# Two attention layers: a new order of the step on all engines

## What was changed

The list FULL_STEP has another order: three query products instead of two before the first turns, all turns of the probabilities ahead of the second value product, three value products together, and the turns of the input between the output products. The tables say anew at which use scores, shifts, exponents, sums, statistics and norms stand, with other ones for layer 1 (`final`); a table entry can hold several groups, and `placed` moves an entry to the next use that a step has. ScalarE's copy of the turns 4 to 7 now waits outright for the value product that last read their slot. The wait before the first query product follows the place of the last input turn.

```diff
@@ -1,5 +1,5 @@
 import math
-from collections import namedtuple
+from collections import defaultdict, namedtuple
 from contextlib import ExitStack
 
 import concourse.bass as bass
@@ -316,9 +316,9 @@
     res_loaded = [sem(f"{name}res_loaded{n}") for n in range(2)]
 
     QT, TURN, PV, XT, OUT = "qt", "turn", "pv", "xt", "out"
-    FULL_STEP = [(QT, 0), (QT, 1), (TURN, 0), (TURN, 1), (QT, 2), (TURN, 2), (TURN, 3), (PV, 0),
-                 (QT, 3), (TURN, 4), (TURN, 5), (PV, 1), (TURN, 6), (TURN, 7), (PV, 2),
-                 (XT, 0), (XT, 1), (PV, 3), (XT, 2), (XT, 3), (OUT, 0), (OUT, 1), (OUT, 2), (OUT, 3)]
+    FULL_STEP = [(QT, 0), (QT, 1), (QT, 2), (TURN, 0), (TURN, 1), (QT, 3), (TURN, 2), (TURN, 3), (PV, 0),
+                 (TURN, 4), (TURN, 5), (TURN, 6), (TURN, 7), (PV, 1), (PV, 2), (PV, 3), (XT, 0), (XT, 1),
+                 (OUT, 0), (XT, 2), (OUT, 1), (XT, 3), (OUT, 2), (OUT, 3)]
     NO_XT_STEP = [use for use in FULL_STEP if use[0] != XT]
     LAST_STEP = [use for use in NO_XT_STEP if use[0] != QT]
     OPENING = [(XT, i) for i in range(4)] + [(QT, i) for i in range(4)] + [(XT, i) for i in range(4)]
@@ -328,13 +328,30 @@
 
 
 
-    PRODUCED = {(TURN, 6): 0, (XT, 0): 1, (OUT, 0): 2, (OUT, 1): 3}
-    SCORES = {(PV, 2): 0, (PV, 3): 1, (OUT, 0): 2, (OUT, 2): 3}
-    EXPONENT = {(PV, 3): 0, (OUT, 0): 1, (OUT, 2): 2}
-    SUM = {(PV, 3): 0, (OUT, 0): 1, (OUT, 2): 2}
-    STATS = {(QT, 0): 0, (QT, 1): 1, (TURN, 1): 2, (QT, 2): 3}
-    NORM = {(TURN, 6): 0, (TURN, 7): 1, (PV, 2): 2, (XT, 0): 3}
-    LAST_NORM = {(TURN, 2): 0, (TURN, 3): 1, (PV, 0): 2, (TURN, 4): 3}
+    PRODUCED = {(TURN, 5): (0,), (PV, 2): (1,), (XT, 0): (2, 3)}
+    LAST_NORM = {(QT, 3): (0,), (PV, 0): (1,), (TURN, 5): (2,), (TURN, 6): (3,)}
+    if final:
+        SCORES = {(TURN, 5): (0,), (PV, 1): (1,), (XT, 0): (2,), (OUT, 1): (3,)}
+        EXPONENT = {(PV, 1): (0,), (XT, 1): (1,), (OUT, 2): (2,)}
+        SUM = {(PV, 2): (0,), (OUT, 1): (1,), (OUT, 2): (2, 3)}
+        STATS = {(QT, 0): (0,), (QT, 1): (1,), (TURN, 0): (2,), (TURN, 1): (3,)}
+        NORM = {(TURN, 6): (0,), (PV, 1): (1,), (PV, 3): (2,), (XT, 0): (3,)}
+    else:
+        SCORES = {(TURN, 5): (0,), (PV, 1): (1,), (XT, 0): (2,), (OUT, 2): (3,)}
+        EXPONENT = {(XT, 0): (0,), (XT, 1): (1,), (OUT, 2): (2,)}
+        SUM = {(XT, 0): (0,), (OUT, 0): (1,), (OUT, 1): (2,), (OUT, 3): (3,)}
+        STATS = {(QT, 0): (0, 1), (QT, 1): (2,), (QT, 2): (3,)}
+        NORM = {(TURN, 5): (0,), (TURN, 6): (1,), (PV, 3): (2, 3)}
+    MEAN, SHIFT = (TURN, 1), (TURN, 3)
+
+    def placed(table, plan):
+
+        found = defaultdict(tuple)
+        for use, groups in table.items():
+            at = FULL_STEP.index(use)
+            found[next(x for x in FULL_STEP[at:] if x in plan)] += groups
+        return found
+
     PEELED = 2
     LOOP_END = NT - 2
 
@@ -586,13 +603,16 @@
                 exponent(0, 0, i)
 
         def step(s):
+            exponents, last_norms = placed(EXPONENT, s.plan), placed(LAST_NORM, s.plan)
             for k, (kind, a) in enumerate(s.plan):
-                if s.has_v and (kind, a) in EXPONENT:
-                    exponent(s.u + 1, 1 - s.par, EXPONENT[kind, a])
-                if final and s.has_last and (kind, a) in LAST_NORM:
-                    last_norm(s.u - 1, 1 - s.par, LAST_NORM[kind, a])
-                if s.has_w and (kind, a) in NORM:
-                    norm(s.u + 2, s.par, [NORM[kind, a]])
+                for i in exponents[kind, a] if s.has_v else ():
+                    exponent(s.u + 1, 1 - s.par, i)
+                for i in last_norms[kind, a] if final and s.has_last else ():
+                    last_norm(s.u - 1, 1 - s.par, i)
+                if s.has_w:
+                    norm(s.u + 2, s.par, NORM.get((kind, a), ()))
+                if kind == TURN and a >= 4:
+                    act.wait_ge(full, s.after((PV, (a - 4) // 2)))
                 if kind != OUT:
                     hi_half(kind, a, s.use, k)
             if s.has_v:
@@ -727,26 +747,25 @@
 
         def step(s):
             v_par, hi = 1 - s.par, s.hi
+            shifts, sums = placed(SCORES, s.plan), placed(SUM, s.plan)
             for k, (kind, a) in enumerate(s.plan):
-                if s.has_v and (kind, a) in SCORES:
-                    softmax_shift(s.u + 1, v_par, s.pair + s.par, SCORES[kind, a])
+                for i in shifts[kind, a] if s.has_v else ():
+                    softmax_shift(s.u + 1, v_par, s.pair + s.par, i)
                 if kind == OUT:
                     residual(s, a, k)
                 else:
                     hi = hi + 1
                     lo_half(kind, a, k, hi)
-                if s.has_w and (kind, a) == (TURN, 5):
+                if s.has_w and (kind, a) == SHIFT:
                     norm_shift(s.u + 2)
-                if s.has_v and (kind, a) in SUM:
-                    softmax_sum(s.u + 1, v_par, SUM[kind, a])
-                if s.has_w and (kind, a) in STATS:
-                    group_stats(s.u + 2, s.par, s.pair + 2, STATS[kind, a])
-                if s.has_w and (kind, a) == (TURN, 3):
+                for i in sums[kind, a] if s.has_v else ():
+                    softmax_sum(s.u + 1, v_par, i)
+                for i in STATS.get((kind, a), ()) if s.has_w else ():
+                    group_stats(s.u + 2, s.par, s.pair + 2, i)
+                if s.has_w and (kind, a) == MEAN:
                     norm_mean(s.u + 2)
                 if final and kind == OUT and a > 0:
                     last_stats(s, a - 1)
-            if s.has_v:
-                softmax_sum(s.u + 1, v_par, SUB - 1)
             if final:
                 last_stats(s, SUB - 1)
                 last_mean(s)
@@ -799,15 +818,14 @@
                 scores(0, 0, i, i >= 2)
 
         def step(s):
+            produced = placed(PRODUCED, s.plan)
             for k, (kind, a) in enumerate(s.plan):
                 if (kind, a) == (QT, 0):
-
-                    pe.wait_ge(free, N_OPEN if isinstance(s.u, int) and s.u == 0 else s.use - 4)
-                before = PRODUCED if final and s.has_w else SCORES
-                if s.has_v and (kind, a) in before:
-                    if before[kind, a] == 0:
+                    pe.wait_ge(free, N_OPEN if isinstance(s.u, int) and s.u == 0 else s.use - 2)
+                for i in produced[kind, a] if s.has_v else ():
+                    if i == 0:
                         pe.wait_ge(free, s.after((QT, 3)))
-                    scores(s.u + 1, 1 - s.par, before[kind, a], True)
+                    scores(s.u + 1, 1 - s.par, i, True)
                 if (kind, a) == (TURN, 0):
                     pe.wait_ge(prob_ready, SUB * (s.u + 1))
                     if s.par == 0:
```

## The program it belongs to

```python
x = x + tanh(g_xattn[0]) * xattn0(layernorm(x), ctx)   # 16 heads of 32, 64 keys, causal mask
x = x + tanh(g_ffn[0])   * ffn0(layernorm(x))          # one of two experts by token, and a shared one
x = x + tanh(g_xattn[1]) * xattn1(layernorm(x), ctx)   # no mask, biases on q, k, v and the output
x = x + tanh(g_ffn[1])   * (layernorm(layernorm(x)) * ln_g + ln_b)   # see below

def xattn(h, ctx):
    q, k, v = h @ Wq, ctx @ Wk, ctx @ Wv               # per head
    p = softmax(q @ k.T * HD ** -0.5)
    return (p @ v) @ Wo
```

## Where the time went without the edit

| | |
|---|---|
| time, median of 3 runs | 2345.39 us (2345.31 to 2346.07) |
| profiled execution, its own time | 2343.53 us |
| its span | 2341.6 us |
| busy: TensorE (PE) | 2156.4 us, 92% |
| busy: VectorE (DVE) | 1025.7 us, 44% |
| busy: ScalarE (ACT) | 904.7 us, 39% |
| busy: GpSimd (POOL) | 899.0 us, 38% |
| mean granted TensorE clock | 0.97 |

### One profiled run, no edit

How to read it: one execution, slowest core, us unless ns; L and a number is a source line. 1 busy time by engine, 2 the same in 40 slices (tenths; PEclk the granted TensorE clock), 3 DMA queues, 4 the chain that set the end, 5 groups by cost and what they waited for, 6 DMA issues and landing times.

```text
span 2341.6 us, 28869 instructions
## 1 busy us (share of the span) xinstructions
PE 2156.4 (92%) x10308; PEld 1800.7 (77%) x10308; DVE 1025.7 (44%) x1695; ACT 904.7 (39%) x1341; POOL 899.0 (38%) x761
## 2 busy tenths in 40 slices
PE   4799998999999999997899999999999985899995
PEld 3688887788888888886688888888888874678874
DVE  4688886432332332331222222222222125789885
ACT  3444534332222222231444444444444433354442
POOL 1222122510000000005465675675675652376685
PEclk8899999999999999998999999999999997899998
DMA  7122141520210201201343443443443432112211
GB/s 258 57 81 77 59 135 54 172 90 1 72 58 14 72 33 38 72 18 63 125 142 104 144 157 103 143 157 103 143 150 102 143 106 90 54 59 95 80 41 72
DMA packets 112708, 218.74 MB, mean 93 GB/s; under 512 B 36457, under 2 KB 36986, under 8 KB 112381
## 3 DMA queue, kind: packets, MB, share of 16 engines
q1 hardware_dynamic: 103452, 191.03, 24.9%
q0 software_dynamic: 9184, 26.76, 3.3%
HBM read 177.88 MB, written 39.88 MB: 93 GB/s over the span
## 4 chain that ended last, share of the span: by engine, by line
PE 74%; DVE 8%; POOL 6%; issue 5%; ACT 3%; DMA 2%; SPq 0%; POOLq 0%; DVEq 0%; ACTq 0%
PE bank L118 14%; PE bank L119 13%; PE bank L120 13%; PE pair L120 10%; PE pair L119 10%; PE pair L118 10%; POOL a_prob L470 1%; POOL order L1072 1%; POOL a_normed L505 1%; PE bank L818 1%; ACT x_tiles L549 1%; DVE a_top L644 1%; DMA ml_stage<-w_all 1%; PE pair L1329 1%; DVE a_mass L651 1%
## 5 line engine op out<-in xcount | busy, mean ns | idle before, releaser
L1288 DVE TENSOR_TENSOR ml_h<-pair,ml_h 128x512 fp32r<-128x512 f32 (+1 forms) x272 | 183.9, 676 | 1082.9 <-ACT pair L1170 1078.9
L1170 ACT ACTIVATE ml_h<-pair,ml_b 128x512 fp32r<-128x512 f32 (+1 forms) x272 | 184.0, 677 | 836.5 <-PE pair L120 832.3
L118 PE MATMUL bank<-ml_w,ml_h 128*128 128x512 f32 x1056 | 417.9, 396 | 33.8 <-DVE ml_h L1288 33.8
L120 PE MATMUL pair<-xt,ml_w 128*128 128x512 f32 (+1 forms) x1088 | 416.8, 383 | 0.0
L118 PE MATMUL pair<-xt,ml_w 128*128 128x512 f32 (+1 forms) x1088 | 416.8, 383 | 0.0
L119 PE MATMUL pair<-xt,ml_w 128*128 128x512 f32 (+1 forms) x1088 | 416.7, 383 | 0.0
L119 PE MATMUL bank<-ml_w,ml_h 128*128 128x512 f32 x1056 | 413.6, 392 | 0.0
L120 PE MATMUL bank<-ml_w,ml_h 128*128 128x512 f32 x1056 | 413.2, 391 | 0.0
L1065 POOL TENSOR_TENSOR ml_w<-ml_stage,ml_w 128x1024 fp32r<-128x1024 f32 x160 | 385.0, 2406 | 0.0
L118 PEld LDWEIGHTS bank<-ml_w,ml_h 128*128 128x128 f32 x1056 | 199.9, 189 | 76.9 <-DVE ml_h L1288 36.1
L118 PEld LDWEIGHTS pair<-xt,ml_w 128*128 128x128 f32 x1088 | 204.9, 188 | 40.7
(11 more groups left out here) (171 smaller groups left out, 3386.6 us busy)
## 6 DMA issues: line engine op xcount, KB each, us to landing
ml_stage<-w_all SPq DMA_DIRECT2D x160, 512.5 KB, 3.7
x_tiles<-x SPq DMA_DIRECT2D x24, 1024.0 KB, 5.7
a_res<-x SPq DMA_DIRECT2D x16, 1024.0 KB, 7.8
ml_other<-w_all SPq DMA_DIRECT2D x32, 256.5 KB, 5.9
ml_res<-x SPq DMA_DIRECT2D x8, 1024.0 KB, 5.6
x1s<-ml_res SPq DMA_DIRECT2D x8, 1024.0 KB, 4.3
x<-a_res SPq DMA_DIRECT2D x7, 1024.0 KB, 4.4
out<-a_res SPq DMA_DIRECT2D x7, 1024.0 KB, 4.5
```

The lines of the kernel that those rows point to most:

```text
L118: pe.matmul(out, w[0], x[1], start=start, stop=False)
L120: return pe.matmul(out, w[1], x[0], start=False, stop=stop)
L1170: last = act.activation(dst, hid_bank[j % 2][:, 0:n], ACT.Relu, bias=b1[:, j:j + 1])
L1288: dve.tensor_tensor(h_hl[:, j % 2, 1, 0:n], hid_bank[j % 2][:, 0:n], h_hl[:, j % 2, 0, 0:n].bitcast(F32), ALU.subtract).then_inc(hid_ready, 1)
```

## Expected

TensorE was taken to set the pace, at 38.9 us of matmuls per layer 0 step, with VectorE close in layer 1. Gains of 14 and 14 us less about 6 us gave 22 of 2345 us: 2323 us, range 2309 to 2340.

## Timing with the edit

Faster: a run takes 0.93% less time than it did.

The changed kernel took 2323.79 us (median of 4 runs, 2323.16 to 2325.56) beside 2345.73 us for the kernel before, a ratio of 0.9907 with a 95% interval of 0.989 to 0.9924. It is faster by 21.9 us.

The account below looks back on a forecast made before the run.

Parts of the forecast that it names:

- the term for layer 1: Layer 1: six steps falling from some 43 us to 40.8 us, counted as 2.4 us each, 14 us in all.
- a discount of 6 us: Taken off the summed gain: about 6 us for new short waits on banks and in the first and last steps.
- single waits: TensorE's waits for norm, value product and probabilities, all to go: 1.39 and 0.94 us in layer 0, 3.7 us per layer 1 step.
- the norms stand two to four uses ahead of the input turns: ScalarE's norms before the third and fourth value products: removes TensorE's wait for normalised input, 1.39 us in a layer 0 step.
- the output product stands behind score products: First output product after three value and two score products: VectorE is done by then, removing 0.94 us in a layer 0 step.
- seven steps of 2.0 us: Layer 0: each step falls from 41.2 us towards 38.9 us of issued matmuls, counted as 2.0 us, 14 us in all.
- nearly full: VectorE in layer 1: 35.1 of 40 us busy, 37.9 us per step, 1 us of room, so the step stays at 40.8 us.
- The third query product: A third query product ahead of the first turn gives GpSimd 2.7 us more for its probabilities.
- The way to the other side: VectorE's first score shift between turns four and five holds up PSUM banks: 3.5 us a step, 2366 us; chance of slower 0.09.

## Afterwards

### Why the prediction was right, and where its reasons were not

I forecast 2323 us with a range of 2309 to 2340 us, and the kernel took 2323.8 us. The direction was right, and so was the source of the gain, the waits of TensorE. That the sum came out within 1 us is luck: the term for layer 1 was 5 us too large, and a discount of 6 us, meant for something else, took about that off again.

**The main cause.** The kernel is 21.9 us faster because TensorE no longer stands still ahead of the input turns and the output products. In a steady step of layer 0 it waited 1.4 us for the last normalised input group, and in every other step 0.9 us for VectorE's low half of the last value product. After the change both waits are gone, and the mean step fell from 40.7 to 38.9 us: over five steady steps the waits went from 9.9 to 1.1 us, and the time fell by 9.3 us. The first step of each layer gained 4.3 and 2.8 us besides, partly by a shorter wait for GpSimd's first probabilities (6.65 to 4.38 us in layer 0). In five steady steps of layer 1 it waited 11.3 us for the norm, 2.4 us for the value product and 1.8 us for GpSimd's probabilities; all three are gone there too, but a new wait of 11.7 us stands in their place, so that the gain of these steps is 4.4 us. The work is the same (10308 matmuls, TensorE busy 2155 us after and 2156 us before).

**Neither part tried by itself does it.** I had argued by single waits: the norms stand two to four uses ahead of the input turns, so that wait goes; the output product stands behind score products, so that wait goes. The first is not what the tables say: in layer 0 the third and fourth norm stand at the last value product, one use ahead of the first input turn, and in layer 1 the fourth stands at the first input turn, where it stood before. What parts the norm from the turn is TensorE's own work, two score products that take 2.9 us: in the steps looked at the last norm ended 2.05 us (layer 0) and 1.37 us (layer 1) ahead of the turn. With the fourth norm alone moved ahead in the old order the kernel took 2344.8 us, no change: the wait for the norm fell from 1.4 to 0.8 us, and that for the value product rose. With the input turns alone spread between the output products in the old order it took 2361.9 us, since only one score product then stood between the last value product and the output product that needs it. With the whole new order but the input turns together it took 2342.2 us: layer 0 still had 10.7 of its 13.5 us, while layer 1 was 6 us slower than before the change, as the first output product waited 2.0 us a step for the bank of the first input turn. So the value and score products, as a distance between what VectorE has to finish and what TensorE needs, give most of the gain of layer 0, and layer 1 needs the spread as well; in layer 1 this was tried only with the blocked shift described below in place. What the new places in the tables give beside the new order of the uses, the runs don't separate. The arithmetic of single waits would have given a gain for the moved norm alone too, wrongly.

**Layer 0 was sized right in total.** I wrote seven steps of 2.0 us, 14 us; layer 0 ended 13.5 us earlier. It is made up otherwise: I took a step of 41.2 us for all of them, but every other one took 40.0 us. Five steady steps gave 9.3 us, 1.9 us each, and the first step alone 4.3 us, where I had expected a loss in the first and last steps.

**Layer 1 was sized wrong.** I wrote six steps of 2.4 us, 14 us (43 less 40.8 us, the step I named, would be 2.2 us); it became 8.6 us shorter, 2.8 us of it in the first step. The steady step fell from 43.0 to 42.1 us, not to 40.8. I took VectorE for nearly full there: its rows say 35.1 of 40 us busy, 37.9 us of a step. That was a misreading. Part of it was an operation of 128 x 4 numbers, the shift of the input norm, which was booked with 2.02 us per step before and 4.05 us after, and with 0.15 us in layer 0. It was blocked, not working: before and after the change it ended 0.02 us behind GpSimd's addition on 128 x 2048 numbers, in all six steps that have both. GpSimd starts that addition as soon as it has made its part of the norm from VectorE's mean. Before, VectorE came to the shift 2.6 us into the addition; the change left less work between the mean and the shift, so that it came 0.5 us into it, stood for nearly all of it, and the low half of a value product behind it came 2.3 us too late for TensorE. When GpSimd's addition was made to wait for the shift, the shift took 0.15 us, TensorE had no wait left in five steps of layer 1, each step took 38.6 us, and the kernel took 2302.4 us. So the blocked shift hid 21.4 us of what the new order can give. Of the 3.5 us by which a step fell, 2.3 us are the wait; 0.4 us go with two steps in which TensorE's granted clock was lower, and the last 0.8 us stay open. VectorE, busy 37.4 of 40 us in that run, still wasn't a bound.

The shift reads both its operands from SBUF. VectorE's low half with one operand in PSUM ran in its usual 0.68 us under GpSimd's next operation on 128 x 2048 numbers. By the Trainium skill, SBUF — State Buffer, section "Who interferes with whom", the ports that the two engines share are an exclusive lock, a VectorE instruction with two SBUF inputs contends with a GpSimd instruction that reads SBUF, and the order of issue decides which of them is blocked. The traces agree: the shift, which started second, took 4.05 us, 2.02 us and 1.95 us in three orders, each time to the end of GpSimd's operation.

**The third query product was misjudged.** I counted it as a help, 2.7 us more for GpSimd's probabilities. With this product put back behind the first turns the kernel took 2315.2 us, 8.6 us less than the changed kernel. In layer 0 it does help, by 5 us, about half of it in the first step (4.38 us of wait instead of 6.99). In layer 1 it moved the mean and the shift close together, and layer 1 lost 11 us by it, more than layer 0 gained; the trace puts this on the blocked shift (4.05 us instead of 1.95), and no run has shown it apart.

**The discount of 6 us was right only in sum.** I had put it on new short waits and on the first and last steps. Of such waits, 0.38 us in every other layer 0 step is there, and the first steps gained 4.3 and 2.8 us instead of losing. The 6 us happened to cover the missing gain of layer 1. The stretch between the layers, whose code is the same, took 2.1 us more. Over the eight kernels traced that stretch took 1540.6 to 1543.4 us (1540.9 before, 1543.0 after, 1540.6 with the shift set apart), so I don't hold the 2.1 us for an effect of the order.

**The way to the other side** that I named was VectorE holding up the banks of the clustered turns. In layer 1 this wait came, 2.3 us a step at the eighth turn. It wasn't the score work that I blamed: that work stayed where it was, and the wait went, when only the shift was set apart.

### What to carry to other kernels

Ahead of a reorder, look for short VectorE operations whose time differs between stages (0.15 us in one, 2 us in another): here the excess was blocked time that counts as busy, and an order that moved the operation relative to a long GpSimd operation doubled it. One wait that makes GpSimd start its long operation after the short one was worth 21 us here, as much as the new order itself. Where an in-order engine is late at one use, moving one producer can just move the wait to the next use, as it did with the norm; check in the timeline that the uses behind it have slack before the wait is counted as gained.

### What the runs showed of the hardware

A 128 x 4 operation of VectorE with two SBUF operands took 0.15 us when free and up to 4.05 us under one GpSimd operation of 4.6 us, and was let in between two GpSimd operations without a gap (it ended at 2168.02 us; the first of them ended at 2168.00 us, the second is shown from 2167.94 us on). The profile books the blocked time as the operation's own. When GpSimd was made to wait for the shift, it lost 0.74 us in front of its addition in the step looked at, and TensorE had no wait in five steps.

TensorE's clock fell now and then in steps with a standstill of 2.3 us. In the changed kernel two of five layer 1 steps had a mean granted clock of 0.96 and were 1.0 us longer than the others; in the kernel before three of five had 0.96 too, but took only 42.9 to 43.2 us where the other two took 42.9 us. With no standstill the clock stayed at 1.00 over five steps. By the Trainium skill, TensorE: Matmul & The Clock Gate, section "What's actually happening", the clock is held at 1.2 GHz when the array has been idle and released by activity; that the steps with standstill are the ones that lost it agrees, and why only some of them did is open.
